# Two attention layers with experts on one Trainium2 core: the maxima's rows split by ScalarE and GpSimd, and contexts of the first three groups copied out by ScalarE and divided by GpSimd

## The chip, the cores and the metric

The kernel runs on one core of a Trainium2 chip. The metric is the device time of one execution in microseconds (us); less is better. The engines are named as in the profile: PE is TensorE (matrix products and transposes), DVE is VectorE, ACT is ScalarE, POOL is GpSimd, SP is SyncE, which issues DMAs here. Each engine runs its own instructions in program order and waits on counting semaphores.

## What is computed

```python
x = L0_attn_a_x                       # 2048 rows of 256 (float32), 16 heads of 16 features
x = x + _L0_attn_a_ref(_layernorm(x), ...)    # causal attention with a bias by distance
x = x + _L0_ffn_ref(_layernorm(x), ...)       # 64 experts, 8 for each row, and a shared one
x = x + _L0_attn_b_ref(_layernorm(x), ...)    # causal attention, keys and values through 64 features
x = x + _L0_ffn_ref(_layernorm(x), ...)

# the core of both attentions, for each head
scores = jnp.where(causal, q @ k.T, NEG)      # (a adds the bias), divided by sqrt(16)
w = jax.nn.softmax(scores, axis=-1)
ctx = w @ v
```

The exact maximum of each row of scores is taken from the scores before their exponentials, as softmax does.

## The kernel before

Four phases follow one another: attention a, experts, attention b, experts. The change lies in the cores of the two attentions, which run from about 60 to 490 us and from 1020 to 1465 us.

The 16 heads are taken in G = 4 groups of four, the 2048 rows in four blocks b of 512 queries. A block (g, b) is one group and one block of queries; groups 0 to 2 go through b = 0 to 3, group 3 through b = 3 to 0. A block of keys j has 128 keys, so that block (g, b) has 4 (b + 1) units (g, b, j), of which the last four, those on the diagonal, need a mask. Block b = 0 has only such units.

For each block the steps are these, with the line of the kernel before and its engine:

- **max**: PE multiplies queries by keys into one of three PSUM banks (the ring `max_banks`, NMAX = 3; L1617, with the diagonal's mask by L1623), and DVE reduces each bank to maxima (L2076 and L2082, `chunk_max`). The last of a block is followed by a reduce to `neg_max` (L2092).
- **turn**: PE transposes `neg_max` into a ring bank, 16 rows of 128 (L1631). DVE casts it to `neg_hi` (L2102) and subtracts that to `neg_lo` (L2104). SP then issues four DMAs (L952) that write both as rows of the operand `Qp`, so that the next product subtracts the maximum itself.
- **qk**: PE multiplies again, into `exp_banks` (L1645), and ACT takes the exponentials to `probs` (L1287); the first qk of a block waits for the four DMAs.
- **pv**: PE multiplies `probs` by the values and a column of ones (L1659), in one PSUM bank for a block. For units on the diagonal POOL first sets the upper triangle of `probs` to zero (affine select, L1125), and the pv waits for that on the semaphore `cut_done`.
- **out**: ACT copies the finished sums to SBUF (L1296).
- **ctx**: PE transposes these sums into a ring bank (L1671); DVE takes the reciprocal of the sums of weights (L2114) and multiplies the 128 x 4 x 64 context by it (L2118).
- In the last group also **turn_ctx** and **project**, the product with the output's weights.

Every max, turn, ctx, turn_ctx and project uses the ring's next bank, so PE may write a bank only when its third last user has been read: DVE counts that in `max_free`, on which `max_bank` in PE waits. `probs` has three buffers (NP), `exp_banks` two.

The order of the work is set by `core_plan`: it simulates all engines with fixed costs in ns, takes at each step the item that could start first, and appends it to `plan`. Each engine then walks that one list and issues its own part of each item, in both layers. The plan is thus one order for all engines. It books the mask of POOL on the clock with the qk of a unit (740 ns), while the code issues that mask when the walk reaches the unit's pv.

## Time and profile before

| | |
|---|---|
| median of 3 runs | 1961.87 us (1959.14 to 1968.58) |
| profiled execution, its time | 1960.69 us |
| profiled execution, its span from first to last instruction | 1958.2 us |
| mean granted clock of TensorE in it | 0.889 of full speed |
| busy in the span: PE, DVE, ACT, POOL | 86%, 74%, 57%, 35% |
| chain that ended last, by engine: PE, DVE, DMA, POOL, issue | 55%, 13%, 11%, 8%, 7% |
| mask, POOL L1125, 128 times | 81.2 us busy, 804.8 us idle before, released by ACT |

Busy time is the time in which an engine executes; a high share doesn't say that others wait for it. The chain is followed back from the last instruction, at each step to what released it, or to the instruction before it on its engine. It can be read over a stretch, as shares by line, or in order of time. "Issue" is time in which an engine waited for nothing that the profile shows. A timeline lists instructions that follow one another as one row with a count; the time in it is from the first's start to the last's end.

### The profile page before, as it was taken

The numbers are of one execution on the slowest core, as the hardware profiler recorded it, in microseconds if no ns is written. First come the engines' busy times: TensorE is split into PE (matmuls) and PEld (weight loads), VectorE is DVE, ScalarE is ACT, GpSimd is POOL, SyncE is SP. The second block draws the span as 40 slices with busy tenths as digits, with TensorE's granted clock in tenths as the row PEclk, the third lists the DMA queues.
The fourth block names the chain that finished last, engine by engine and source line by source line (L and its number), as shares of the span: only waits on it lengthen the run. The fifth ranks groups of instructions, "written<-read, shape, count | busy, mean of one in ns | idle before, by whom it ended". The sixth has DMA issues, their size and how long they took to land.

```text
span 1958.2 us, 36352 instructions
## 1 busy us (share of the span) xinstructions
PE 1685.3 (86%) x12410; PEld 1043.4 (53%) x12410; DVE 1440.4 (74%) x3081; ACT 1115.4 (57%) x1975; POOL 680.2 (35%) x764
## 2 busy tenths in 40 slices
PE   6899999999878789987788999999999787999910
PEld 5545444445556677775334454544446466777710
DVE  5688988887578764886547889898875788558843
ACT  2155757567557677664232547575674676776610
POOL 6000101000247556445660001010012574664466
PEclk9678989889978999999895879898899898999965
DMA  6540120300165656665852203021002555666644
GB/s 234 174 70 2 31 38 12 56 2 2 33 264 164 185 170 197 204 201 182 246 179 58 38 2 56 11 42 26 2 4 73 232 176 178 200 200 203 204 146 118
DMA packets 127905, 225.94 MB, mean 115 GB/s; under 512 B 15364, under 2 KB 91028, under 8 KB 123444
## 3 DMA queue, kind: packets, MB, share of 16 engines
q1 hardware_dynamic: 103152, 156.49, 26.5%
q0 software_dynamic: 24576, 67.14, 12.7%
q8 instruction: 105, 1.72, 0.4%
q14 instruction: 72, 0.59, 0.1%
HBM read 124.20 MB, written 98.84 MB: 114 GB/s over the span
## 4 chain that ended last, share of the span: by engine, by line
PE 55%; DVE 13%; DMA 11%; POOL 8%; issue 7%; ACT 3%; SPq 1%; ACTq 0%; DVEq 0%; POOLq 0%
PE late_banks L1659 14%; PE late_banks L1617 12%; PE exp_banks L1645 8%; PE late_banks L1449 5%; PE exp_banks L1466 5%; POOL ring_t L1043 4%; DMA expert_rows<-outs_t 4%; POOL ring_t L1038 4%; DMA ring_t<-token_rows,index_t 3%; DVE chunk_max_t L2076 3%; DVE inter_t L1957 2%; DMA ring_t<-expert_rows,rows_of_t 2%; PE late_banks L1482 2%; PE late_banks L1623 2%; ACT probs_t L1287 2%
## 5 line engine op out<-in xcount | busy, mean ns | idle before, releaser
L1287 ACT ACTIVATE probs_t<-exp_banks 128x1024 f32<-128x1024 f32 (+3 forms) x640 | 538.8, 896 | 318.7 <-PE exp_banks L1645 316.2
L2076 DVE TENSOR_REDUCE chunk_max_t<-late_banks 128x1 f32<-128x512 f32 (+1 forms) x960 | 601.7, 682 | 98.2 <-PE late_banks L1617 79.6
L1125 POOL TENSOR_SCALAR_AFFINE_SELECT probs_t<-probs_t 128x512 f32<-128x512 f32 x128 | 81.2, 635 | 804.8 <-ACT probs_t L1287 804.8
L1659 PE MATMUL late_banks<-probs_t,values_t 128*32 128x512 f32 (+3 forms) x2560 | 318.2, 572 | 1.9 <-POOL probs_t L1125 1.1
L1449 PE MATMUL late_banks<-tokensT_t,fetched_t 128*128 x2048 | 299.2, 291 | 11.1 <-issue 5.0
L1043 POOL DMA_INDIRECT ring_t<-expert_rows,rows_of_t x256 | 243.3, 950 | 188.1 <-DVE x_sb_t L1975 128.3
L1038 POOL DMA_INDIRECT ring_t<-token_rows,index_t x256 | 248.9, 972 | 139.5 <-PE late_banks L1424 75.7
L1957 DVE TENSOR_TENSOR inter_t<-late_banks,silu_t 64x256 f32<-64x256 f32 x512 | 217.5, 425 | 83.3 <-ACT silu_t L1208 72.5
L1449 PEld LDWEIGHTS late_banks<-tokensT_t,fetched_t 128*128 128x128 f32 x2048 | 255.1, 196 | 42.0 <-issue 23.5
L1617 PE MATMUL late_banks<-contextT_t,Qp_t 50*128 50x512 f32 (+7 forms) x640 | 236.2, 515 | 7.8 <-DVE values_t L2045 2.1
L1466 PE MATMUL exp_banks<-fetched_t,inter_t 64*128 64x128 f32 x2048 | 187.5, 302 | 41.7 <-DVE inter_t L1957 40.6
L1617 PE MATMUL late_banks<-Kp_t,Qp_t 50*128 50x512 f32 (+7 forms) x640 | 215.8, 471 | 2.1 <-DVE chunk_max_t L2076 1.5
L1191 ACT ACTIVATE fetched_t<-weights_t 128x384 f32 x320 | 159.0, 519 | 74.3 <-PE exp_banks L1466 58.6
L1975 DVE SCALAR_TENSOR_TENSOR x_sb_t<-ring_t,row_top_t,x_sb_t 128x256 f32<-128x256 f32 x256 | 122.8, 480 | 98.0 <-DMA ring_t<-expert_rows,rows_of_t 93.7
L1617 PEld LDWEIGHTS late_banks<-contextT_t,Qp_t 50*128 50x128 f32 (+1 forms) x640 | 116.1, 220 | 128.4 <-DVE chunk_max_t L2076 103.5
L1466 PEld LDWEIGHTS exp_banks<-fetched_t,inter_t 64*128 64x128 f32 x2048 | 137.6, 190 | 84.9 <-DVE inter_t L1957 63.9
L1214 ACT ACTIVATE outs_t<-exp_banks 128x512 f32<-128x512 f32 x256 | 150.6, 588 | 42.4 <-PE exp_banks L1466 23.0
L1617 PEld LDWEIGHTS late_banks<-Kp_t,Qp_t 50*128 50x128 f32 (+1 forms) x640 | 103.9, 203 | 131.2 <-DVE chunk_max_t L2076 102.7
L1645 PE MATMUL exp_banks<-Qp_t,contextT_t 52*128 52x512 f32 (+7 forms) x640 | 147.7, 439 | 12.8 <-DMA Qp_t<-neg_lo_t 8.8
L1645 PE MATMUL exp_banks<-Qp_t,Kp_t 52*128 52x512 f32 (+7 forms) x640 | 142.2, 423 | 7.6 <-ACT probs_t L1287 5.3
L1623 PE MATMUL late_banks<-cut_t,ident_t 64*128 64x128 bf16 (+1 forms) x1024 | 128.6, 230 | 0.0
L1947 DVE COPY fetched_t<-weights_t 128x384 f32 x192 | 83.8, 436 | 59.4 <-PE exp_banks L1466 54.7
(225 smaller groups left out, 1851.1 us busy)
## 6 DMA issues: line engine op xcount, KB each, us to landing
expert_rows<-outs_t SPq DMA_DIRECT2D x256, 256.0 KB
weights_t<-in_experts SPq DMA_DIRECT2D x8, 1728.0 KB, 13.9
Qp_t<-q_rows SPq DMA_DIRECT2D x12, 768.0 KB
weights_t<-in_experts SPq DMA_DIRECT2D x4, 2112.0 KB, 9.7
q_rows<-part_hi_t SPq DMA_DIRECT2D x16, 512.0 KB, 3.6
k_rows<-part_hi_t SPq DMA_DIRECT2D x16, 512.0 KB, 4.2
Kp_t<-k_rows SPq DMA_DIRECT2D x8, 768.0 KB
q_rows<-part_lo_t SPq DMA_DIRECT2D x16, 256.0 KB, 4.8
```

The source lines that it names most:

```text
L1038: pool.indirect_dma_start(ring[:, slot, :], None, token_rows[f][:, :], bass.IndirectOffsetOnAxis(ap=index[h][:, n:n + 1], axis=0))\
L1043: pool.indirect_dma_start(ring[:, slot, :], None, expert_rows[f][h][:, :], bass.IndirectOffsetOnAxis(ap=rows_of[:, t, k:k + 1], axis=0))\
L1191: act.activation(fetched[:, n % NFETCH, blk, :], weights[:, bass.ds(fetches[n][blk], EW)], ACT.Copy)\
L1287: act.activation(probs[:, e % NP, 2 * p:2 * p + 2, off:QB], exp_banks[sq % 2][:, :, off:QB], ACT.Exp, scale=D ** -0.5).then_inc(exp_done, 1)
L1449: last = pe.matmul(bank[:, blk * P:(blk + 1) * P], fetched[:, n % NFETCH, blk, k * P:(k + 1) * P], tokensT[:, bass.ds(starts_of[n][blk] + ...
L1466: last = pe.matmul(down_bank(n, side)[:, blk * P:(blk + 1) * P], inter[rows, n % 2, blk * P:(blk + 1) * P], fetched[rows, n % NFETCH, blk, ...
L1617: last = pe.matmul(bank[:, begin:end], Qp[s][rows, p, t * P:(t + 1) * P], Kp[s][rows, p, c * QB:c * QB + end - begin], start=True, stop=c < b)
L1623: last = pe.matmul(bank[:, end - P + a * HALF:end], ident16[rows, a, :], cut16[rows, a, a * HALF:P], start=False, stop=a == 1)
L1645: last = pe.matmul(exp_banks[sq % 2][:, hh, off:QB], Kp[s][rows, p, j * P:(j + 1) * P], Qp[s][rows, p, b * QB + off:(b + 1) * QB], start=T ...
L1659: last = pe.matmul(pv_banks[n % NPV][32 * h:32 * h + 32, off:QB], values[:, j, GH * g + h, :], probs[:, e % NP, h, off:QB], start=(j == 0) ...
L1957: dve.tensor_tensor(inter[side * EI:(side + 1) * EI, n % 2, :], up, silu[0:EI, n % 2, :], ALU.mult)\
L2076: op = dve.tensor_reduce(chunk_max[:, b, p, chunk_row(r), chunk_col(b, r, c)], bank[:, 0:n].rearrange("q (p k) -> q p k", p=len(parts)), A ...
```

## The change

A new rule `by_scalar` is true for every turn and for the contexts of groups 0 to 2. These go to other engines:

- **turn**: ACT copies the transposed maxima twice from the bank, to `neg_hi` (rounded) and to `neg_all`, and then frees the bank. POOL subtracts `neg_lo = neg_all - neg_hi` in SBUF and counts `neg_low`, on which SP's DMAs now wait. DVE has no part.
- **ctx** of groups 0 to 2: ACT copies 128 x 272 numbers (64 features and one sum of weights for 16 rows of heads) to `ctx_turned` and frees the bank. A new plan item **scale** follows when three more ring uses have been planned (SCALE_BEHIND): DVE takes the reciprocal from SBUF to `inv_turned`, and POOL multiplies into `context`. Contexts of group 3 stay with DVE.
- **the ring**: banks are freed by two counts, `max_free` (by DVE) and `max_eased` (by ACT). `slot_freed` says for each use which count and which value; PE's `max_bank` and other waits ask it.
- **the planner**: turns cost ACT 480 and POOL 550 ns in place of 600 of DVE, contexts ACT 420 in place of 720 of DVE, a scale DVE 180 and POOL 1000. The order of all engines follows from these.

There are 32 turns and 24 moved contexts in the two layers. The diff, cut to its core:

```diff
+SCALE_BEHIND = 3
...
+def by_scalar(item):
+
+    return item[0] == "turn" or item[0] == "ctx" and item[1] < G - 1
...
         elif kind == "turn":
             issue = pe = whole(start + TURN)
-            dve = max(dve, pe + SIGNAL) + 600
-            max_bank_free[uses % NMAX] = dve + 50
+            act = max(act, pe + SIGNAL) + 480
+            max_bank_free[uses % NMAX] = act + 50
             uses += 1
-            turned[item[1:]] = dve + ROWS_BACK
+            pool = max(pool, act + 50) + 550
+            turned[item[1:]] = pool + ROWS_BACK
...
         elif kind == "ctx":
             issue = pe = whole(start + CTX)
-            dve = max(dve, pe + SIGNAL) + 720
-            max_bank_free[uses % NMAX] = dve + 50
+            if by_scalar(item):
+                act = max(act, pe + SIGNAL) + 420
+                max_bank_free[uses % NMAX] = act + 50
+                to_scale.append((uses + SCALE_BEHIND, ("scale", *item[1:]), act + 50))
+            else:
+                dve = max(dve, pe + SIGNAL) + 720
+                max_bank_free[uses % NMAX] = dve + 50
+                contexts_at["ctx", item[2]] = dve + 50
...
+        if to_scale and uses > to_scale[0][0]:
+            _, scale, there = to_scale.pop(0)
+            plan.append(scale)
+            dve = max(dve, there) + 180
+            pool = max(pool, dve + 50) + 1000
...
+        def slot_freed(layer, item):
+
+            if by_scalar(item):
+                return max_eased, layer * MS + freed_no[item] + 1
+            return max_free, layer * (MU - MS) + freed_no[item] + 1
...
-                    sp.wait_ge(max_free, layer * MU + mu_of["turn", g, b] + 1)
+                    sp.wait_ge(neg_low, n + 1)
...
+                    if item[0] == "turn":
+                        n = block_no(layer, item[1], item[2])
+                        pool.wait_ge(neg_high, n + 1)
+                        pool.wait_ge(*slot_freed(layer, item))
+                        pool.tensor_tensor(neg_lo[:, n % 2, :], neg_all[:, n % 2, :], neg_hi[:, n % 2, :].bitcast(F32),
+                                           ALU.subtract).then_inc(neg_low, 1)
+                    elif item[0] == "scale":
+                        _, g, b = item
+                        n = scale_no(layer, g, b)
+                        pool.wait_ge(inv_ready, n + 1)
+                        out = context[:, b * TPB:(b + 1) * TPB, g * GH * D:(g + 1) * GH * D]
+                        inv = inv_turned[:, n % 2, :].rearrange("p (t h o) -> p t h o", h=GH, o=1)
+                        pool.tensor_tensor(out.rearrange("p t (h d) -> p t h d", h=GH),
+                                           ctx_turned[:, n % 2, :, 0:D].rearrange("p (t h) d -> p t h d", h=GH),
+                                           inv.broadcast_to([P, TPB, GH, D]), ALU.mult).then_inc(ctx_scaled, 1)
                     if item[0] == "pv" and item[3] >= TPB * item[2]:
...
+                    elif item[0] == "turn":
+                        n = block_no(layer, item[1], item[2])
+                        mu = layer * MU + mu_of[item]
+                        bank = max_banks[mu % NMAX][0:GH * TPB, 0:P]
+                        act.wait_ge(max_product, mu + 1)
+                        if n >= 2:
+                            act.wait_ge(neg_in, 64 * (n - 1))
+                        act.activation(neg_hi[:, n % 2, :], bank, ACT.Copy).then_inc(neg_high, 1)
+                        act.activation(neg_all[:, n % 2, :], bank, ACT.Copy).then_inc(max_eased, 1)
+                    elif item[0] == "ctx" and by_scalar(item):
+                        n = scale_no(layer, item[1], item[2])
+                        mu = layer * MU + mu_of[item]
+                        act.wait_ge(max_product, mu + 1)
+                        if n >= 2:
+                            act.wait_ge(ctx_scaled, n - 1)
+                        act.activation(ctx_turned[:, n % 2, :, :],
+                                       max_banks[mu % NMAX].rearrange("p (t r) -> p t r", r=2 * D)[:, :, 0:D + 1], ACT.Copy)\
+                            .then_inc(max_eased, 1)
...
-                    pe.wait_ge(max_free, n - NMAX + 1)
+                    layer, at = (n - NMAX) // MU, (n - NMAX) % MU
+                    pe.wait_ge(*slot_freed(layer, slot_items[at]))
...
-                        pe.wait_ge(max_free, layer * MU + mu_of["ctx", G - 1, b] + 1)
+                        pe.wait_ge(ctx_scaled, (layer + 1) * SCALES)
+                        pe.wait_ge(*slot_freed(layer, ("ctx", G - 1, b)))
...
-                    elif item[0] == "turn":
+                    elif item[0] == "scale":
+                        n = scale_no(layer, item[1], item[2])
+                        dve.wait_ge(*slot_freed(layer, ("ctx", *item[1:])))
+                        dve.reciprocal(inv_turned[:, n % 2, :], ctx_turned[:, n % 2, :, D]).then_inc(inv_ready, 1)
+                    elif item[0] == "ctx" and not by_scalar(item):
                         _, g, b = item
-                        n = block_no(layer, g, b)
-                        mu = layer * MU + mu_of[item]
-                        bank = max_banks[mu % NMAX][0:GH * TPB, 0:P]
-                        dve.wait_ge(max_product, mu + 1)
-                        if n >= 2:
-                            dve.wait_ge(neg_in, 64 * (n - 1))
-                        dve.tensor_copy(neg_hi[:, n % 2, :], bank).then_inc(neg_high, 1)
-                        dve.wait_ge(neg_high, n + 1)
-                        dve.tensor_tensor(neg_lo[:, n % 2, :], bank, neg_hi[:, n % 2, :].bitcast(F32), ALU.subtract)\
-                            .then_inc(max_free, 1)
-                    elif item[0] == "ctx":
-                        _, g, b = item
-                        n = block_no(layer, g, b)
+                        n = layer * NB + DOWN.index(b)
```

What it moves is shown at the change from block (0, 3) to block (1, 0).

PE there before (L1645 is qk, L1617 max, L1659 pv, L1671 the transposes of ctx (0, 3); the pv of 512 columns is (1, 0, 0), that of 384 is (1, 0, 1)):

```order
L1645 MATMUL exp_banks<-Qp_t,Kp_t 128x256 x2
L1659 MATMUL late_banks<-probs_t,values_t 32x512 x4
L1671 MATMUL late_banks<-ident_t,sums_t 128x128 x4
L1617 MATMUL late_banks<-Kp_t,Qp_t 128x512 x2
L1645 MATMUL exp_banks<-Qp_t,Kp_t 128x256 x2
L1645 MATMUL exp_banks<-Qp_t,Kp_t 128x128 x2
L1659 MATMUL late_banks<-probs_t,values_t 32x384 x4
```

and after (L1723 is qk, L1695 max, L1737 pv, L1749 ctx):

```order
L1723 MATMUL exp_banks<-Qp_t,Kp_t 128x256 x2
L1695 MATMUL late_banks<-Kp_t,Qp_t 128x512
L1737 MATMUL late_banks<-probs_t,values_t 32x512 x4
L1749 MATMUL late_banks<-ident_t,sums_t 128x128 x4
L1695 MATMUL late_banks<-Kp_t,Qp_t 128x512
L1723 MATMUL exp_banks<-Qp_t,Kp_t 128x256 x2
L1695 MATMUL late_banks<-Kp_t,Qp_t 128x512
L1723 MATMUL exp_banks<-Qp_t,Kp_t 128x128 x2
L1695 MATMUL late_banks<-Kp_t,Qp_t 128x512
L1737 MATMUL late_banks<-probs_t,values_t 32x384 x4
```

Maxima stand between the other items: three between the context and pv (1, 0, 1), where two stood.

DVE at the same place before, with its waits (late_banks0 and late_banks1 are PSUM tiles, the ring's banks among them; the reciprocal and the multiply are those of ctx (0, 3)):

```order
L2076 TENSOR_REDUCE chunk_max_t<-late_banks1 128x1 [waits max_product]
L2076 TENSOR_REDUCE chunk_max_t<-late_banks0 128x1 [waits max_product] x2
L2076 TENSOR_REDUCE chunk_max_t<-late_banks1 128x1 [waits max_product]
L2114 RECIPROCAL inv_den_t<-late_banks0 128x16 [waits inv_done,max_product]
L2118 TENSOR_TENSOR context_t<-late_banks0,inv_den_t 128x4x64 [waits inv_done]
L2076 TENSOR_REDUCE chunk_max_t<-late_banks0 128x1 [waits max_product]
L2076 TENSOR_REDUCE chunk_max_t<-late_banks1 128x1 [waits max_product]
```

and after (the last three reduces ahead of the reciprocal are those of the three maxima behind the context):

```order
L2155 TENSOR_REDUCE chunk_max_t<-late_banks1 128x1 [waits max_product]
L2155 TENSOR_REDUCE chunk_max_t<-late_banks0 128x1 [waits max_product]
L2155 TENSOR_REDUCE chunk_max_t<-late_banks1 128x1 [waits max_product]
L2155 TENSOR_REDUCE chunk_max_t<-late_banks0 128x1 [waits max_product]
L2176 RECIPROCAL inv_turned_t<-ctx_turned_t 128x16 [waits max_eased]
L2155 TENSOR_REDUCE chunk_max_t<-late_banks0 128x1 [waits max_product]
L2155 TENSOR_REDUCE chunk_max_t<-late_banks1 128x1 [waits max_product]
```

The reciprocal now reads SBUF and stands three reduces later; the multiply has left DVE.

POOL in the first part of the attention before, with its waits (52 masks in a row are those of all blocks up to the last but one):

```order
L1108 CAST w_post_t<-w_post_raw_t 128x512 [waits wpost_in,ident_ready]
L1110 TENSOR_TENSOR w_post_t<-w_post_raw_t,w_post_t 128x512 [waits wpost_split]
L1114 TENSOR_TENSOR x_sb_t<-x_sb_t,bias_rows_t 128x4096 [waits bias_in]
L1125 AFFINE_SELECT probs_t<-probs_t 128x4x128 [waits exp_done] x52
L981 TENSOR_SCALAR var_eps_t<-mean_var_t 128x4 [waits aggr_done]
```

and after, from the turns of (0, 3), (1, 0) and (1, 1) on (the five masks are the four of block (0, 3) and that of unit (1, 0, 0); the first multiply is the scale of (0, 3), the second that of (1, 0)):

```order
L1168 TENSOR_TENSOR neg_lo_t<-neg_all_t,neg_hi_t 16x128 [waits max_eased,neg_high] x3
L1184 AFFINE_SELECT probs_t<-probs_t 128x4x128 [waits exp_done] x5
L1176 TENSOR_TENSOR context_t<-ctx_turned_t,inv_turned_t 128x4x64 [waits inv_ready]
L1184 AFFINE_SELECT probs_t<-probs_t 128x4x128 [waits exp_done] x3
L1176 TENSOR_TENSOR context_t<-ctx_turned_t,inv_turned_t 128x4x64 [waits inv_ready]
L1168 TENSOR_TENSOR neg_lo_t<-neg_all_t,neg_hi_t 16x128 [waits max_eased,neg_high]
L1184 AFFINE_SELECT probs_t<-probs_t 128x4x128 [waits exp_done] x4
```

The scale of (0, 3) stands between the masks of units (1, 0, 0) and (1, 0, 1), with a wait for DVE's reciprocal; the same holds for (1, 3) and block (2, 0).

## Rows read from the trace of the kernel before

**Rows 1.** Section 1 of the page: busy us of each engine, share, instructions

```profile
PE 1685.3 (86%) x12410; PEld 1043.4 (53%) x12410; DVE 1440.4 (74%) x3081; ACT 1115.4 (57%) x1975; POOL 680.2 (35%) x764
```

**Rows 2.** Chain of waits, shares by line: 60 to 490, then 176 to 262

```profile
by line: PE late_banks L1659 30.2%; PE late_banks L1617 25.7%; PE exp_banks L1645 16.7%; DVE chunk_max_t L2076 6.6%; PE late_banks L1623 3.8%; DMA Qp_t<-neg_lo_t 2.5%; ACT probs_t L1287 2.3%; SPq L952 2.1%; issue 1.7%; DMA k_rows<-part_lo_t
...
by line: PE late_banks L1659 38.6%; PE late_banks L1617 30.6%; PE exp_banks L1645 20.4%; ACT probs_t L1287 2.9%; PE late_banks L1623 2.8%; PE late_banks L1671 2.0%; DVE chunk_max_t L2076 1.5%; PE late_banks L1631 0.8%; ACT sums_t L1296 0.7%
```

**Rows 3.** Chain in order of time, 120 to 134: start us, us, what

```profile
122.43 0.17 DVE inv_den_t L2114
...
122.63 0.42 DVE context_t L2118
...
127.27 0.26 DVE neg_max_t L2092
...
127.67 0.39 PE late_banks L1631
...
128.72 0.20 DVE neg_hi_t L2102
...
128.94 0.29 DVE neg_lo_t L2104
```

**Rows 4.** Waits, 60 to 470: engine, what waited for, us, times, longest

```profile
PEld exp_banks L1645 <- DMA Qp_t<-neg_lo_t: 9.9, 7, 4.8
```

**Rows 5.** Timeline, 216 to 220: start us, us, engine, what [idle before, releaser]

```profile
216.94 0.63 POOL L1125 TENSOR_SCALAR_AFFINE_SELECT probs_t<-probs_t 128x512 f32<-128x512 f32 x1 [1.26 <-ACT probs_t L1287]
...
217.81 0.50 PE L1617 MATMUL late_banks<-Kp_t,Qp_t 50*128 50x512 f32 x2
...
217.91 0.26 DVE L2114 RECIPROCAL inv_den_t<-late_banks 128x16 f32<-128x16 f32 x1 [0.83 <-PE late_banks L1671]
...
218.21 0.42 DVE L2118 TENSOR_TENSOR context_t<-late_banks,inv_den_t 128x256 f32<-128x256 f32 x1
...
218.42 0.85 PE L1659 MATMUL late_banks<-probs_t,values_t 128*32 128x384 f32 x8
...
218.55 3.08 DVE L2076 TENSOR_REDUCE chunk_max_t<-late_banks 128x1 f32<-128x512 f32 x5
219.13 0.63 POOL L1125 TENSOR_SCALAR_AFFINE_SELECT probs_t<-probs_t 128x512 f32<-128x512 f32 x1 [1.55 <-ACT probs_t L1287]
```

**Rows 6.** Groups by line: engine, names, shapes, count, busy us, mean ns, idle

```profile
L1201 ACT ACTIVATE tokensT_t<-late_banks 128x256 f32<-128x256 f32 x256 | 90.7, 376 | 47.2 <-PE late_banks L1424 45.8
...
L1125 POOL TENSOR_SCALAR_AFFINE_SELECT probs_t<-probs_t 128x512 f32<-128x512 f32 x128 | 81.2, 635 | 804.8 <-ACT probs_t L1287 804.8
...
L1009 POOL TENSOR_TENSOR x_sb_t<-x_sb_t,outs_t 128x512 f32<-128x512 f32 x16 | 25.1, 1567 | 2.4 <-ACT outs_t L1153 2.0
...
L1296 ACT ACTIVATE sums_t<-late_banks 128x512 f32<-128x512 f32 x32 | 19.4, 605 | 36.4 <-PE late_banks L1659 36.4
...
L1016 POOL TENSOR_TENSOR inter_t<-ring_t 128x256 f32<-128x256 f32 x16 | 14.3, 893 | 36.9 <-ACT ring_t L1165 36.9
L2118 DVE TENSOR_TENSOR context_t<-late_banks,inv_den_t 128x256 f32<-128x256 f32 x32 | 13.6, 424 | 1.1
...
L2104 DVE TENSOR_TENSOR neg_lo_t<-late_banks,neg_hi_t 16x128 fp32r<-16x128 f32 x32 | 8.9, 278 | 1.1
...
L2102 DVE CAST neg_hi_t<-late_banks 16x128 fp32r<-16x128 f32 x32 | 8.7, 271 | 6.5 <-PE late_banks L1631 6.5
...
L2114 DVE RECIPROCAL inv_den_t<-late_banks 128x16 f32<-128x16 f32 x32 | 8.1, 253 | 35.7 <-PE late_banks L1671 35.7
```

**Rows 7.** Windows: stretch, us, PE PEld DVE ACT POOL, PEclk, DMA, GB/s

```profile
681.30:684.10 2.80, 0.00 (x0) 0.00 (x0) 0.84 (x2) 1.76 (x5) 0.00 (x0) 1.00 0.24 83
684.20:687.50 3.30, 3.20 (x16) 2.68 (x16) 2.48 (x6) 0.96 (x3) 0.00 (x0) 0.50 0.53 179
```

**Rows 8.** Timeline, 488 to 492, columns as in Rows 5

```profile
490.73 0.63 POOL L1125 TENSOR_SCALAR_AFFINE_SELECT probs_t<-probs_t 128x512 f32<-128x512 f32 x1 [1.30 <-ACT probs_t L1287]
...
491.51 0.85 PE L1659 MATMUL late_banks<-probs_t,values_t 128*32 128x384 f32 x8
```

More of the change, by code:

```diff
@@ L162, in core_plan @@
     pv_bank_free = 0.0
+    to_scale = []
     def width(b, j):
@@ L533, in build @@
         inv_den = tile("inv_den", [P, 2, TPB * GH], F32, core)
+        neg_all = tile("neg_all", [GH * TPB, 2, P], F32, core)
+        ctx_turned = tile("ctx_turned", [P, 2, TPB * GH, D + 1], F32, core)
+        inv_turned = tile("inv_turned", [P, 2, TPB * GH], F32, core)
         core.close()
@@ L760, in build, with wait_slots, scale_no @@
         MU = len(mu_of)
+        slot_items = list(mu_of)
+        freed_no = {}
+        for item in slot_items:
+            freed_no[item] = sum(by_scalar(i) == by_scalar(item) for i in freed_no)
+        MS = sum(by_scalar(item) for item in slot_items)
+        def slot_freed(layer, item):
+            if by_scalar(item):
+                return max_eased, layer * MS + freed_no[item] + 1
+            return max_free, layer * (MU - MS) + freed_no[item] + 1
+        def wait_slots(engine, layers):
+            engine.wait_ge(max_free, layers * (MU - MS))
+            engine.wait_ge(max_eased, layers * MS)
+        SCALES = (G - 1) * NB
+        def scale_no(layer, g, b):
+            return layer * SCALES + BLOCKS.index((g, b))
         PV = len(e_of) // 2
@@ L1687, in attention @@
                         bank = max_bank(layer * MU + mu_of[item])
-                        pe.wait_ge(max_free, layer * MU + mu_of["turn_ctx", 2 * i // TPB, KC - 1] + 1)
+                        pe.wait_ge(*slot_freed(layer, ("turn_ctx", 2 * i // TPB, KC - 1)))
                         pe.wait_ge(wpost_split, 2 * (layer + 1))
@@ L1692, in attention @@
                 router(layer, 1)
-                pe.wait_ge(max_free, (layer + 1) * MU)
+                wait_slots(pe, layer + 1)
             pe.wait_ge(ident_ready, 1)
@@ L2084, in attention @@
                         if number == len(bank_items(b)) - 1:
-                            dve.wait_ge(max_free, mu + 1)
+                            dve.wait_ge(*slot_freed(layer, item))
                             if bn >= 2:
@@ L2121, in attention @@
                         if (g, b) == BLOCKS[-1]:
-                            dve.wait_ge(max_free, layer * MU + mu_of["project", TPB - 1] + 1)
+                            dve.wait_ge(*slot_freed(layer, ("project", TPB - 1)))
                             statistics(phase, 1)
@@ L2141, in attention @@
                         if i % 2:
-                            dve.wait_ge(max_free, mu + 1)
+                            dve.wait_ge(*slot_freed(layer, item))
                             if i // 2 != 1:
```

8 lines of the change are left out of this document (5 added, 3 removed).

## The prediction, made before the changed kernel had run

> **What bounds the kernel now.** The change touches only the two attention cores, so the whole-page shares come first and the chain of waits in those stretches second. Over the span PE is busy 86%, DVE 74%, ACT 57% and POOL 35% [rows 1]. That DVE is three quarters busy says nothing on what a DVE instruction is worth; the chain does. In attention a (60 to 490 us) PE's three lines, the probability product L1659, the score product for maxima L1617 and the score product for exps L1645, hold 72.6% of the chain and DVE's reduce L2076 only 6.6%. In a long stretch of whole blocks (176 to 262) PE holds 89.6% by the same three lines and DVE 1.5% [rows 2]. DVE's share gathers at the heads of blocks, where maxima of a new block must be reduced before its scores may start; the chain there runs through the context's reciprocal and multiply and then through a row of reduces to the turn of the maxima [rows 3]. So the reader is to see two regimes: in the stretches PE's order is what costs, and a PE instruction that waits is lost time; at a few heads DVE is the bound.
>
> **What goes off DVE.** The 32 turns take two DVE steps each, 8.7 + 8.9 = 17.6 us. Of 32 contexts 24 lose reciprocal and multiply from DVE, 24/32 x (8.1 + 13.6) = 16.3 us, and get back 24 reciprocals of at most 0.25 us each, 6.1 us [rows 6]. Relief: 17.6 + 16.3 - 6.1 = 27.8 us of DVE's 1440. It counts only where DVE is on the chain.
>
> By the Trainium skill (Perfetto Trace Analysis, Optimizing Scalar/DVE Operations) work should leave a saturated VectorE for ScalarE or even GpSimd, with the warning that GpSimd shares a read port with VectorE, so that the second move may not help. By the rule taken whole, all 27.8 us would come back, the first rival's floor below; the trace shows 1.5% of the chain on DVE in the stretch, so I do not take it. By the warning DVE's reduces would lengthen; no row here shows that.
>
> **Heads.** Where a context stands in a DVE-bound head, 0.17 + 0.42 us [rows 3] leave the chain and a reciprocal of about 0.2 comes in: -0.4. I count that at two heads of each layer, those of blocks (0, 2) and (0, 3): 4 x 0.4 = **-1.6**. At the head of (0, 1) the scale of the first context stands on POOL ahead of the turn's subtract, which gives the gain back. At the heads of group 1 and 2 the new plan issues the last probability product two maxima earlier, so that two more reduces (2 x 0.62, rows of five in 3.08 us [rows 5]) remain in the head against 0.4 + 0.5 gained: nothing.
>
> **Turns.** Before, from neg_max (ends 127.53) to neg_lo (ends 129.23) it takes 1.70 us: PE 0.39, one reduce more, then the cast and subtract on DVE [rows 3]. After: PE as before to 128.05; two ScalarE copies of 128 columns, by the line through 0.376 us for 256 columns and 0.605 for 512 about 0.26 each; one POOL subtract, by the line through 0.893 (256 columns) and 1.567 (512) about 0.56 [rows 6]. That gives 128.05 + 0.52 + 0.56 = 129.13 and two hand-overs: equal. Ends: +-0.3 on the seven or so turns of each layer that PE waits for behind SP's four DMAs [rows 4], so 0 (-4 to +4); I take **0**. The DMA issues themselves and SP's place do not change; SP waits for POOL's count where it waited for DVE's.
>
> **ScalarE.** It gains 2 x 0.26 in 32 turns and about 0.39 us (0.376 plus 16 columns) in 24 contexts, 26 us. Queued behind them are exps, for which PE waits two units later; ACT's exps hold 2.9% of the chain in the stretch [rows 2], and PE itself makes no score during a turn (0.39) or a context. I take **0** and keep +1 as an end. If that cover were gone it is the third rival.
>
> **POOL: a wait that is new.** POOL had only the masks (affine selects, 0.635 us each [rows 6]) in the core. Now it runs a scale, which waits for DVE's reciprocal, and it runs in the order of the plan. The plan books the mask with the scores but the code issues it at its probability product, so the planner does not see what follows: at the first block of groups 1 and 2 (block 0, where already the first units are diagonal and need a mask) the scale of (0, 3), or (1, 3), stands on POOL between the masks of the first and the second unit. Behind it queue three masks, and PE, which runs in order, waits for them in the second product. The place is at 218.42 [rows 5], where PE starts that product; its mask had ended at 217.57 (216.94 + 0.63). After, step by step:
> - The context's product is followed on PE by a maximum, which ends as now at about 218.31 (217.81 + 0.50).
> - The plan holds the reciprocal back by three ring uses, so DVE first runs three reduces of 0.616 (3.08 over 5): 220.16.
> - Reciprocal 0.2: 220.36. Multiply on POOL: no row shows it; the nearest is 0.893 for a two-tensor operation of 128 x 256, ends 0.635 (the mask) and 1.567 (twice the columns) [rows 6]. 221.25 with 0.893, as that has the same shape.
> - Mask 0.635: 221.89, with two hand-overs 222.0.
> - PE would be ready at 218.42 and one maximum more (0.25): 218.7. It waits **3.3 us**.
> Ends: 220.16 + 0.17 + 0.64 + 0.63 = 221.6, that is 2.9; 220.16 + 0.25 + 1.57 + 0.64 = 222.6 against 218.5, that is 4.1. In this stretch PE is the chain, so the wait is lost. Two per layer, and both layers walk the same plan: 4 x 3.3 = **+13.2** (11.6 to 16.4). The other scales stand ahead of masks whose products are far off, since a block beyond the first begins with undivided units.
>
> **The clock after such a wait.** In the trace a stretch of 2.8 us without a matmul was followed by 3.3 us at a granted clock of 0.50 (1.2 GHz of 2.4) with PE 3.2 us busy [rows 7]. If each of the four waits brings that, half of 3.3 is lost at most, 1.65; PE may also be granted its full clock through it, 0. I take 1.0: **+4** (0 to 6.6).
>
> **The last group.** Turn (3, 0)'s subtract now stands on POOL ahead of the mask of a product that starts at 491.51, 0.15 us after its mask ends at 491.36 [rows 8]. The subtract waits for PE's turn and two copies, so the mask comes about 1.0 later: **+2** in two layers (0 to 2.6).
>
> **Sum.** The profiled execution took 1960.7 us with a span of 1958.2; the median of the runs shown is 1961.9, 1.2 above it, and I work on the former. 1960.7 - 1.6 + 13.2 + 4 + 2 = **1978**.
>
> **Rivals.**
> 1. Faster: POOL's wait is hidden, because the reciprocal comes sooner than I reckon or PE has other work, and relief counts at all block heads. In seven heads per layer 0.55 for the turn and 0.42 for the context: 14 x 0.97 = 13.6, **1947**; with the whole 27.8, 1933. It decides if the mask ends before 218.7, so 3.3 us sooner. For it: 6.6% of the chain on DVE [rows 2]; against: three reduces stand in DVE's order ahead of the reciprocal.
> 2. No change: the wait is there at its low end, 4 x 2.9 = 11.6, without a slower clock, and the heads give 13.6 back: 1960.7 + 11.6 - 13.6 + 2 = **1961**. For it: turns and contexts do stand in the heads [rows 3]; against: neg_max must still wait for the same reduces.
> 3. Slower by ScalarE: its 26 us fall in the chain, because each copy delays an exp for which PE waits: 1960.7 + 26 = **1987**. Against: ACT is busy 57% [rows 1] and holds 2.9%.
>
> **How the numbers follow.** Forecast 0.55 (1970 to 1986), rival 1 0.12, rival 2 0.25, rival 3 0.08. The high end of all terms is 1960.7 - 1.6 + 16.4 + 6.6 + 2.6 + 1 = 1986, with rival 3 within 1988; down to 1957 the range takes in rival 2. What is left out is rival 1 and some tails, 0.2. A measurement of this kernel can tell about 0.5%, 9.8 us, from no change: 1952 to 1972. Slower: 0.55 less 0.05 of it below 1972, and 0.08: 0.58. Same: 0.25 + 0.05 + 0.01 = 0.31. Faster: 0.11.
>
> **What would show it.** In the profile after: four waits of PE's probability product on POOL's mask, near 3.3 us each, about 219 to 222, and at the first block of group 2, and again in attention b; POOL's multiply idle before it, released by DVE's reciprocal; after each wait slices with a granted clock of 0.50; DVE's busy time near 1413, POOL's near 719 (24 x 0.89 + 32 x 0.56 = 39 more), ACT's near 1141. If the waits are under 2 us, the step with the three reduces is wrong; if PE waits for ACT's exps at contexts and turns, rival 3 holds; if heads shrink by over 0.5 us each, rivals 1 or 2.

## The result, and the profile after

The changed kernel takes 2015.8 us (median of 10 runs, 1999.5 to 2034.7) against 1968.3 us of the kernel before (10 runs): ratio 1.023, interval 1.0188 to 1.0272. The forecast was 1978, so the sign is right and the size is not: 17 us were forecast and about 47 came. The profiled execution took 2016.6 us, its span is 2014.1 us, and TensorE's mean granted clock fell from 0.889 to 0.869. The profiled execution of the kernel before (1960.7) lies near the low end of that kernel's runs (1959.1 to 1986.0), so the two profiles differ by 56 us, some 8 more than the medians; sizes are therefore taken from ratios where there are any.

The first part of the page answers to [rows 1]:

```profile
PE 1725.9 (86%) x12410; PEld 1060.0 (53%) x12410; DVE 1414.0 (70%) x2993; ACT 1137.0 (56%) x2063; POOL 708.0 (35%) x820
```

DVE has lost 26.4 us (27.8 were reckoned), POOL gained 28 and ACT 22. But PE, with the same 12410 products, is busy 40.6 us longer: the same products take longer. The forecast had that only as a small term. The chain of attention a (60 to 515) is as before in kind, with DVE's reduce at 5.7% against 6.6% [rows 2]:

```profile
by line: PE late_banks L1737 30.8%; PE late_banks L1695 27.6%; PE exp_banks L1723 16.9%; DVE chunk_max_t L2155 5.7%; PE late_banks L1701 3.9%; DMA Qp_t<-neg_lo_t 2.1%; issue 1.7%; SPq L996 1.7%; DMA k_rows<-part_lo_t 1.6%; PE late_banks L17
```

The groups by line price the new operations:

```profile
L1176 POOL TENSOR_TENSOR context_t<-ctx_turned_t,inv_turned_t 128x256 f32<-128x256 f32 x24 | 14.8, 619 | 166.5 <-DVE inv_turned_t L2176 166.5
...
L1168 POOL TENSOR_TENSOR neg_lo_t<-neg_all_t,neg_hi_t 16x128 fp32r<-16x128 f32 x32 | 14.3, 448 | 292.0 <-ACT neg_all_t L1367 292.0
...
L1374 ACT ACTIVATE ctx_turned_t<-late_banks 128x272 f32<-128x272 f32 x24 | 9.5, 397 | 20.0 <-PE late_banks L1749 19.7
...
L1366 ACT ACTIVATE neg_hi_t<-late_banks 16x128 fp32r<-16x128 f32 x32 | 8.3, 260 | 83.9 <-PE late_banks L1709 83.9
...
L1367 ACT ACTIVATE neg_all_t<-late_banks 16x128 f32<-16x128 f32 x32 | 8.0, 249 | 0.0
...
L2176 DVE RECIPROCAL inv_turned_t<-ctx_turned_t 128x16 f32<-128x16 f32 x24 | 5.8, 243 | 0.0
```

The timeline of the changed kernel at block (1, 0), the place of [rows 5]:

```profile
216.28 0.40 ACT L1374 ACTIVATE ctx_turned_t<-late_banks 128x272 f32<-128x272 f32 x1 [0.74 <-PE late_banks L1749]
...
216.71 1.89 DVE L2155 TENSOR_REDUCE chunk_max_t<-late_banks 128x1 f32<-128x512 f32 x3 [0.81 <-PE late_banks L1695]
...
218.52 0.24 DVE L2176 RECIPROCAL inv_turned_t<-ctx_turned_t 128x16 f32<-128x16 f32 x1
218.84 0.62 POOL L1176 TENSOR_TENSOR context_t<-ctx_turned_t,inv_turned_t 128x256 f32<-128x256 f32 x1 [4.99 <-DVE inv_turned_t L2176]
219.41 1.22 POOL L1184 TENSOR_SCALAR_AFFINE_SELECT probs_t<-probs_t 128x512 f32<-128x512 f32 x2
...
220.19 1.48 PE L1737 MATMUL late_banks<-probs_t,values_t 128*32 128x384 f32 x8 [2.96 <-POOL probs_t L1184]
```

The reader sees the forecast's chain link by link: the copy is ready at 216.68, but three reduces come first, then the reciprocal, the multiply, the mask, and PE has stood still for 2.96 us. The same wait stands at block (2, 0) and twice in attention b (2.97, 2.96, 2.96). In PE's waits from 60 to 2000 us the four stand in this row (us in all, times, longest), with two of 1.35 us that follow below; the kernel before waits 1.1 us in all there:

```profile
PE late_banks L1737 <- POOL probs_t L1184: 15.9, 10, 3.0
```

What comes after it is new. Windows of the kernel before, of the changed one and, in the third fence, of an experiment below in which only that wait is gone (columns as in [rows 7]):

```profile
220.30:234.00 13.70, 13.70 (x130) 7.30 (x129) 12.38 (x24) 11.32 (x13) 1.23 (x2) 1.00 0.01 2
```

```profile
217.30:220.10 2.80, 0.00 (x0) 0.00 (x0) 1.46 (x4) 0.41 (x2) 1.26 (x3) 1.00 0.00 0
220.30:234.00 13.70, 13.70 (x89) 7.91 (x88) 6.64 (x10) 6.90 (x8) 0.97 (x2) 0.50 0.01 1
```

```profile
220.30:234.00 13.70, 13.70 (x136) 7.77 (x135) 11.59 (x21) 11.17 (x16) 2.48 (x4) 1.00 0.00 1
```

After the wait TensorE is granted 1.2 GHz (0.50) for 13.7 us. PE is busy all that time in all three kernels, but it gets 89 products done where the others get 130 and 136. At the rate of the third, 13.7 x (1 - 89/136) = 4.7 us are lost, more than the wait itself; that is an estimate, since the three windows don't hold the same products. The stretches at 0.50 that begin within 2 us of the ends of the four waits last 13.7, 3.4, 17.1 and 13.7 us; at these places the kernel before has none. Summed over the whole trace, all stretches at 0.50 make 437 us before and 530 after; the expectations below call that the half-clock total.

The other wait that was forecast, for the mask behind turn (3, 0), answers to [rows 8]:

```profile
516.65 0.44 POOL L1168 TENSOR_TENSOR neg_lo_t<-neg_all_t,neg_hi_t 16x128 fp32r<-16x128 f32 x1 [2.04 <-ACT neg_all_t L1367]
517.06 1.21 POOL L1184 TENSOR_SCALAR_AFFINE_SELECT probs_t<-probs_t 128x512 f32<-128x512 f32 x2
...
517.83 0.85 PE L1737 MATMUL late_banks<-probs_t,values_t 128*32 128x384 f32 x8 [1.35 <-POOL probs_t L1184]
```

It costs 1.35 us in each layer. In this execution PE's product runs at 2.4 GHz behind it (0.85 us, as in [rows 8]); in other kernels with the same wait the clock fell behind it, as is shown below.

### The profile page after: what moved, and what is told of

The parts are those of the page before. It is cut to its first block, busy times and chain, and to the rows that moved or that the text cites. A ratio compares the mean times of both kernels' runs of the same rounds, so it can differ in the third digit from the quotient of the medians.

```text
span 2014.1 us, 36442 instructions
## 1 busy us (share of the span) xinstructions
PE 1725.9 (86%) x12410; PEld 1060.0 (53%) x12410; DVE 1414.0 (70%) x2993; ACT 1137.0 (56%) x2063; POOL 708.0 (35%) x820
## 4 chain that ended last, share of the span: by engine, by line
PE 61%; DVE 12%; DMA 9%; issue 7%; POOL 6%; ACT 3%; SPq 1%; DVEq 0%; ACTq 0%; POOLq 0%
PE late_banks L1737 15%; PE late_banks L1695 13%; PE exp_banks L1723 8%; PE late_banks L1526 7%; PE exp_banks L1543 7%; POOL ring_t L1087 4%; DMA ring_t<-expert_rows,rows_of_t 3%; DMA ring_t<-token_rows,index_t 3%; DVE inter_t L2036 3%; DVE chunk_max_t L2155 2%; PE late_banks L1501 2%; PE late_banks L1701 2%; PE late_banks L1559 2%; DMA expert_rows<-outs_t 2%; DVE hot_t L1857 1%
## 5 line engine op out<-in xcount | busy, mean ns | idle before, releaser
L1737 PE MATMUL late_banks<-probs_t,values_t 128*32 128x512 f32 (+3 forms) x2560 | 335.8, 601 | 16.2 <-POOL probs_t L1184 15.9
L1695 PE MATMUL late_banks<-contextT_t,Qp_t 50*128 50x512 f32 (+7 forms) x640 | 236.4, 518 | 11.5 <-DVE chunk_max_t L2155 4.1
L1695 PE MATMUL late_banks<-Kp_t,Qp_t 50*128 50x512 f32 (+7 forms) x640 | 226.8, 495 | 3.9 <-DVE chunk_max_t L2155 3.0
L1695 PEld LDWEIGHTS late_banks<-contextT_t,Qp_t 50*128 50x128 f32 (+1 forms) x640 | 113.4, 221 | 138.7 <-DVE chunk_max_t L2155 103.7
L1695 PEld LDWEIGHTS late_banks<-Kp_t,Qp_t 50*128 50x128 f32 (+1 forms) x640 | 108.0, 215 | 145.7 <-DVE chunk_max_t L2155 90.0
L1723 PE MATMUL exp_banks<-Qp_t,contextT_t 52*128 52x512 f32 (+7 forms) x640 | 158.1, 457 | 9.4 <-DMA Qp_t<-neg_lo_t 8.6
L1723 PE MATMUL exp_banks<-Qp_t,Kp_t 52*128 52x512 f32 (+7 forms) x640 | 151.3, 444 | 7.8 <-ACT probs_t L1346 4.7
## 6 DMA issues: line engine op xcount, KB each, us to landing
weights_t<-in_experts SPq DMA_DIRECT2D x8, 1728.0 KB, 13.7
```

Of the source, the lines that this page charges most:

```text
L1695: last = pe.matmul(bank[:, begin:end], Qp[s][rows, p, t * P:(t + 1) * P], Kp[s][rows, p, c * QB:c * QB + end - begin], start=True, stop=c < b)
L1723: last = pe.matmul(exp_banks[sq % 2][:, hh, off:QB], Kp[s][rows, p, j * P:(j + 1) * P], Qp[s][rows, p, b * QB + off:(b + 1) * QB], start=T ...
L1737: last = pe.matmul(pv_banks[n % NPV][32 * h:32 * h + 32, off:QB], values[:, j, GH * g + h, :], probs[:, e % NP, h, off:QB], start=(j == 0) ...
```

## The experiments

Theory A: the four waits and the half clock behind them are most of the loss. Theory B: the waits cost only their own 12 us, and the clock falls because of the new order and the turns' new way. Theory C: the turns' way over three engines makes the loss.

**Only POOL's order.** In the changed kernel the two scales that stand ahead of masks are held until the masks of the next block are issued:

```diff
                     if item[0] == "scale":
+                        if item[2] == NB - 1 and item[1] < G - 2:
+                            held = item
+                        else:
+                            scale(item)
...
+                        if held is not None and b == 0 and j == TPB - 1:
+                            scale(held)
```

> The changed kernel, with POOL's scales of (0, 3) and (1, 3) held until the four masks of the next block have been issued; nothing else moves. Theory A (the four waits of PE for POOL's mask and the half clock that follows each are most of the loss): the waits of 2.96 us are gone, and so are the stretches at 1.2 GHz that begin at 220, 333, 1220 and 1333 us, 48 us in all; 2014 - 12 - 24 = about 1978 us of span, ratio to the kernel before 1.005 to 1.012. Theory B (the waits cost only their own 12 us, and the half clock comes from the new order and the turns' new way at the heads): the half-clock total stays near 530 us, span about 2002, ratio 1.016 or more.

Measured: 1973.0 us, ratio 1.0025 (0.999 to 1.006), under the 1.005 to 1.012 of theory A; half-clock total 466 us. Moving two instructions of POOL per layer gives 0.0205 x 1968 = 40 us back. The waits were 4 x 2.96 = 11.8 of that, so some 28 us more went with them. Where they stand is read from the traces, as the time from the start of the first probability product of a block (g, 0) to that of the last one of the block after it, (g, 1) (us):

| from, to | before | changed | scales held |
|---|---|---|---|
| a (1, 0), (1, 1) | 24.17 | 32.88 | 24.09 |
| a (2, 0), (2, 1) | 24.16 | 28.49 | 24.10 |
| b (1, 0), (1, 1) | 24.18 | 33.73 | 24.12 |
| b (2, 0), (2, 1) | 24.18 | 32.74 | 24.09 |

The four places grow by 31.2 us against the kernel before, 11.8 of it waiting and 19.4 the slow clock behind the waits, 4.8 for each. The other 9 or so of the 28 stand elsewhere. In these two profiles, whose spans differ by 39.8, two later heads of attention a take 12.6 us more in the changed kernel than with the scales held (51.6 against 44.5 from the first probability product of block (2, 3) to that of (3, 3), and 45.0 against 39.5 from there to (3, 2)), as their stretches at 0.50 are longer: 30.7 us from 384 on against 13.7, and 20.5 from 442 on against 10.2. The rest of the trace is some 4 us shorter. That these two go with the waits is not shown. Theory A holds for the four places, and B falls.

**Only the wait, in the kernel before.** The mask of the second unit of (1, 0) and (2, 0) is repeated, nothing else:

```diff
+                        for _ in range(AGAIN if b == 0 and j == 1 and g in (1, 2) else 0):
+                            again += 1
+                            pool.affine_select(out=triangle, in_=triangle, compare_op=ALU.is_ge, fill=0.0, base=0,
+                                               pattern=[[0, GH], [1, P]], channel_multiplier=-1).then_inc(cut_again, 1)
+                            pool.wait_ge(cut_again, again)
```

> The kernel before, with the mask of the second unit of blocks (1, 0) and (2, 0) issued six times more (the same triangle set to zero again), so that POOL gives it free some 4 us later and PE's product waits about 3 us, four times in all. Theory A: each wait is followed by 10 us or more at 1.2 GHz, so 12 + 20 to 28 us: ratio to the kernel before 1.015 to 1.02. Theory B: the waits alone, 12 us: ratio about 1.006, half-clock total as before, near 437 us.

Measured with AGAIN = 6: 2006.7 us, ratio 1.0188 (1.0162 to 1.0213). The timeline and the window behind the first wait:

```profile
217.96 4.15 POOL L1130 TENSOR_SCALAR_AFFINE_SELECT probs_t<-probs_t 128x512 f32<-128x512 f32 x6 [1.26 <-ACT probs_t L1295]
...
222.95 1.46 PE L1667 MATMUL late_banks<-probs_t,values_t 128*32 128x384 f32 x8 [3.45 <-POOL probs_t L1133]
```

```profile
223.10:236.80 13.70, 13.70 (x91) 7.89 (x85) 7.24 (x11) 6.85 (x8) 0.93 (x2) 0.50 0.01 1
```

Four waits of 3.45 us, 13.8 us in all, cost 37 us (0.0188 x 1970), without anything of the change. In the measure of the table the four places take 33.1, 33.1, 36.9 and 33.0 us, together 39.4 more than before: 13.8 of waiting and 25.6 of slow clock, which is all of the loss. The half clock belongs to the wait.

**Each half of the change alone.** `by_scalar` is true for contexts only, or for turns only, and what it leaves goes by DVE as before:

```diff
-    return item[0] == "turn" or item[0] == "ctx" and item[1] < G - 1
+    return item[0] == "ctx" and item[1] < G - 1
...
+    return item[0] == "turn"
```

> Only the contexts of groups 0 to 2 are moved to ScalarE and GpSimd; the turns stay on DVE as before. Theory A: the scale still stands ahead of the masks at blocks (1, 0) and (2, 0), so the four waits of about 3 us and their half clock are there: ratio 1.015 to 1.02. Theory C (the turns' new way over three engines makes the loss): ratio under 1.008.

Contexts only: 2006.0 us, ratio 1.017 (1.0134 to 1.0205), with four waits of 2.96.

> Only the turns are moved to ScalarE and GpSimd; all contexts stay on DVE as before, and there is no scale. Theory A: no wait for POOL's mask but that behind turn (3, 0), 1.35 us in each layer: ratio 0.998 to 1.006. Theory C: ratio 1.012 or more.

Turns only: 1977.2 us, ratio 1.0013 (0.9981 to 1.0044), with the two waits of 1.35 behind turn (3, 0) alone. Theory C falls.

**Shorter waits.** First in the change itself, then by fewer repeats:

```diff
-SCALE_BEHIND = 3
+SCALE_BEHIND = 0
```

> The changed kernel with SCALE_BEHIND = 0: the reciprocal stands on DVE right behind the context's copy in place of three reduces later; POOL's order is the same, the scale still ahead of the mask. If the three reduces make the length of the wait (my step), it falls from 2.96 by 3 x 0.62 to about 1.1 us. If a wait of that length brings no half clock, as the one of 1.35 behind turn (3, 0) seems to bring none, ratio 1.002 to 1.006; if each wait brings it whatever its length, 1.014 or more.

```profile
224.73 0.25 DVE L2176 RECIPROCAL inv_turned_t<-ctx_turned_t 128x16 f32<-128x16 f32 x1 [0.80 <-ACT ctx_turned_t L1374]
225.07 0.62 POOL L1176 TENSOR_TENSOR context_t<-ctx_turned_t,inv_turned_t 128x256 f32<-128x256 f32 x1 [3.19 <-DVE inv_turned_t L2176]
225.64 1.23 POOL L1184 TENSOR_SCALAR_AFFINE_SELECT probs_t<-probs_t 128x512 f32<-128x512 f32 x2
226.42 0.85 PE L1737 MATMUL late_banks<-probs_t,values_t 128*32 128x384 f32 x8 [1.18 <-POOL probs_t L1184]
```

The wait is 1.18 us (1.1 expected), so the three reduces made its length. Ratio 1.0068 (1.0034 to 1.0101), just above the 1.002 to 1.006 expected without a half clock: 13 us, of which the waits, 4 x 1.18 and 2 x 1.35, are 7.4. In the profile three of the four waits have no half clock behind them and take 25.9 us in the measure of the table; the last has 10.2 us of it and takes 30.2. Both waits of 1.35 us have 6.8 us at 0.50 behind them here, which the expectation, going by the changed kernel's trace, took for nothing.

> The kernel before with four masks more in place of six at the same four units: a wait of PE of 3.45 less 2 x 0.68 = about 2.1 us. The wait itself costs 8.4 us in all; with a half clock after each as behind 3.45 us, ratio 1.013 to 1.018; without, 1.003 to 1.006.

> The kernel before with two masks more: a wait of about 0.7 us, four times, 2.8 us in all. Without a half clock ratio 1.000 to 1.003; with one after each, 1.010 or more.

Four masks: waits of 2.06 us, ratio 1.0105 (1.0067 to 1.0142), under what a half clock behind each was to cost and over what none was. The four windows behind the waits, in order:

```profile
216.60:230.00 13.40, 13.40 (x129) 7.38 (x129) 11.11 (x21) 9.82 (x12) 1.05 (x2) 1.00 0.01 1
320.30:331.90 11.60, 11.60 (x89) 7.11 (x81) 7.02 (x11) 6.82 (x8) 0.89 (x2) 0.56 0.01 1
1195.40:1209.00 13.60, 13.60 (x92) 8.23 (x85) 7.24 (x11) 6.85 (x8) 0.79 (x2) 0.50 0.00 1
1308.10:1321.70 13.60, 13.60 (x90) 7.81 (x91) 7.24 (x11) 6.85 (x8) 1.01 (x2) 0.50 0.00 1
```

Three of four fell. Two masks: waits of 0.65 us, ratio 0.9973 (0.9948 to 0.9999), no slower than before, and none fell. In the profiled executions a wait of 0.65 was followed by a half clock in 0 of 4 cases, 1.18 in 1, 2.06 in 3, 2.96 and 3.45 in 4 (2.96 in both kernels that have it). The wait of 1.35 in the last group stands in six of the kernels, the changed one among them, and a half clock begins within 2.1 us of its end in 6 of 12 cases; in the ten kernels in which PE does not wait at that product, in 0 of 20.

**Masks early.** POOL issues each mask where the planner books it, at the unit's second score product:

```diff
-                    if item[0] == "pv" and item[3] >= TPB * item[2]:
-                        _, g, b, j, _ = item
+                    if item[0] == "qk" and item[4] == 1 and item[3] >= TPB * item[2]:
+                        _, g, b, j, _, _ = item
```

> The changed kernel, with POOL's masks issued where the planner books them, at the second score product of a unit, in place of at its probability product. That takes the masks of units (1, 0, 1) and (2, 0, 1) ahead of the scales and those of the last group ahead of turn (3, 0). Theory A: neither the waits of 2.96 us nor those of 1.35 us, half-clock total under 470 us, ratio 0.995 to 1.003, some 3 us under the kernel with only the scales held. Theory B: ratio 1.012 or more.

1975.3 us, ratio 1.0006 (0.9972 to 1.0039). In both layers together PE waits 1.7 us for masks, in place of 15.9. So with every new wait gone the change is worth nothing that can be measured, although DVE has 26 us less to do.

**Is it the standing still?** In the changed kernel PE issues ten products more while it waits, first with 48 rows in one half of the array, then with all 128 rows:

```diff
+                        if b == 0 and j == 1 and g in (1, 2):
+                            spare = max_bank(layer * MU + ring)
+                            for _ in range(FILLERS):
+                                pe.matmul(spare[:, :], Qp[g % 2][rows, 0, 0:P], Kp[g % 2][rows, 0, 0:QB],
+                                          start=True, stop=True)
...
+                                pe.matmul(spare[:, :], w_post[:, 0, 0, 0:P], w_post[:, 0, :, :].rearrange("p k e -> p (k e)"),
+                                          start=True, stop=True)
```

> The changed kernel; at each of the four places PE issues ten score products more (into the bank that the next maximum writes anew), while it waits for POOL's mask. The wait for the mask stays, only PE is busy in it for some 2.5 us. Theory A, sharpened (the half clock follows because PE stands still, not because of what it waits for): no stretch at 1.2 GHz begins at the four places, the 12 us of waits stay: ratio 1.006 to 1.012. If the half clock comes whatever PE does there: 1.02 or more.

A miss for theory A as sharpened: 2019.9 us, ratio 1.023 (1.0205 to 1.0255). The ten products keep PE busy, and in attention a the clock falls at their end all the same (341 us is like 228), in attention b it does not:

```profile
228.80:231.30 2.50, 2.49 (x10) 1.75 (x10) 1.22 (x3) 0.17 (x1) 1.20 (x3) 0.99 0.00 0
231.30:245.00 13.70, 13.68 (x89) 8.01 (x88) 6.64 (x10) 6.91 (x8) 1.24 (x3) 0.50 0.01 1
...
1228.20:1230.70 2.50, 2.48 (x10) 1.76 (x10) 1.23 (x3) 0.18 (x1) 1.19 (x3) 1.00 0.00 0
1230.80:1244.50 13.70, 13.70 (x132) 7.33 (x132) 9.85 (x17) 10.84 (x14) 1.77 (x3) 1.00 0.01 3
```

So PE need not stand still for the clock to fall at these places.

> As the run in which PE issues ten products more at each of the four places, but each filler now has all 128 rows and 128 columns of the array (the output's weights by themselves, 512 columns) in place of 48 rows in one half. In that run the half clock began right at the end of fillers that had kept PE busy for 2.54 us, so being busy as the profile counts it was not enough. If it matters how much of the array a product fills, the half clock does not follow now: ratio 1.006 to 1.012, profiled half-clock total under 490 us. If no product at that place keeps the clock (so that it falls for something else, as the wait's mere place): 1.02 or more.

1997.2 us, ratio 1.0108 (1.0071 to 1.0144), and none of the four places falls:

```profile
228.00:230.70 2.70, 2.57 (x13) 1.81 (x13) 1.33 (x3) 0.29 (x2) 1.28 (x3) 1.00 0.00 0
230.70:244.00 13.30, 13.30 (x130) 7.13 (x130) 9.85 (x17) 10.43 (x13) 1.77 (x3) 1.00 0.01 1
```

The product behind the fillers starts at 230.68, no earlier than the mask allows (the first of the masks ends at about 230.6). In the measure of the table each of the four places takes 27.1 us, 3.0 more than with the scales held, and that is the wait alone; in the changed kernel they took 28.5 to 33.7. So where the clock did not fall the wait's own time is all that is left of the loss, and the rest was the clock. By the ratios the kernel takes 24 us (0.0122 x 1970) less than the changed one, and as much less than the run with 48 rows. Between these two runs, whose code differs only in the fillers (their shape and what they read) and in a wait for the weights, the four places make 11.4 us in the profiles, by the two that fell; where the rest lies is not shown. The column of PE's busy time doesn't tell the two kinds of filler apart. Whether their shape makes the difference, or the numbers that they read, no run separates.

The Trainium skill (TensorE: Matmul & The Clock Gate, HAM oscillation — how this bites in real kernels) describes a kernel in which each wait for a transfer lets the clock fall, so that the next tile starts slowly. The runs agree for waits for a mask of 2.96 us, behind which it fell in 8 of 8 cases. That it can also fall behind a PE busy for 2.49 us of 2.50 is shown by the first window with 48 rows.

**The heads.** At block heads the kernel before runs at 0.50 too, for 10.2 to 23.9 us each. Four kernels tried to prevent that where seven or more maxima follow one another (`paced`): each maximum's product issued twice, in the kernel before and in the changed one with early masks; and a filler of 128 rows ahead of such products in the kernel before, of 512 columns or of 256:

```diff
-                        for p, r, c in parts:
+                        for p, r, c in parts * (2 if item in paced else 1):
...
+                        if item in paced:
+                            pe.wait_ge(wpost_split, 2 * (layer + 1))
+                            pe.matmul(bank[:, :], w_post[:, 0, 0, 0:P], w_post[:, 0, :, :].rearrange("p k e -> p (k e)"),
+                                      start=True, stop=True)
```

> The kernel before, with every score product for maxima issued twice where seven or more of them follow one another with no other product between (the heads of blocks, where DVE's reduces of about 0.64 us pace PE, whose product takes about 0.25). Theory A, carried over: PE thinly busy at the heads is what brings the 13.7 us at 1.2 GHz there (124 to 138, 165 to 182 and so on, ten such stretches), so a PE kept busy gives up to 10 x 13.7 x 0.4 = 50 us back: ratio 0.975 to 0.99. If the doubled products lengthen the heads themselves, 1.00 or more.

> The changed kernel with the masks at the scores and with the same doubled products at the heads. Theory A: as the kernel before with doubled products, 0.975 to 0.99, and less DVE work at the heads now counts if PE's clock no longer hides it: a few us under that. If the relief of DVE is worth nothing: the same as that kernel.

> The kernel before with one filler of all 128 rows and 512 columns ahead of each full score product for maxima where seven or more maxima follow one another (84 in all), into the bank that the product then writes anew. Theory A with what the full-row fillers showed: PE keeps 2.4 GHz at those heads (124 to 138, 165 to 182, 421 to 432 and the same in attention b), and 6 stretches of some 13.7 us give back up to 6 us each: ratio 0.982 to 0.995. If a filler and a product take more than DVE's reduce (0.64 us), the heads get longer: 1.00 or more.

> As the run before it, but a filler of 256 columns (about 0.13 us at 2.4 GHz) ahead of every score product in those rows of maxima, those with the diagonal's mask too (210 in all). If 256 columns are enough to keep the clock: ratio 0.98 to 0.995. If they are not, the fillers run at 1.2 GHz and the ratio is 1.00 to 1.01.

None brought the gain hoped for: 1.0244 (1.0218 to 1.0271), 1.0298 (1.0269 to 1.0326), 1.016 (1.0115 to 1.0205) and 1.0585 (1.0551 to 1.062), the last outside both of its ranges. Stretches at 0.50 still stand at the heads in all four profiles (of 6.8 to 34.1 us in the first). In the third, PE and DVE at the head of block (0, 2), two timelines (engines apart):

```profile
128.27 0.79 PE L1623 MATMUL late_banks<-w_post_t 128*128 128x512 f32 x1
129.00 0.79 PE L1629 MATMUL late_banks<-contextT_t,Qp_t 50*128 50x512 f32 x1
129.72 0.80 PE L1623 MATMUL late_banks<-w_post_t 128*128 128x512 f32 x1
```

```profile
135.62 0.69 DVE L2088 TENSOR_REDUCE chunk_max_t<-late_banks 128x1 f32<-128x512 f32 x1 [0.75 <-PE late_banks L1629]
137.07 0.69 DVE L2088 TENSOR_REDUCE chunk_max_t<-late_banks 128x1 f32<-128x512 f32 x1 [0.76 <-PE late_banks L1629]
```

The clock had fallen at 125.7, ahead of the first filler at 128.27, so filler and product take 0.72 us each from start to start, and a maximum comes every 1.45 us where DVE needs 0.69: now DVE waits for PE. Why the other three are slower is not shown. What a head without a half clock would be worth, and whether less work on DVE would count there, stays open.

## Why the prediction was wrong

- **What bounds the kernel** was right: PE is the bound in the stretches, and 26 us less on DVE bring nothing that can be measured (1.0006 and 1.0025 where the waits are gone). The first rival (13.6 to 27.8 us gained) falls with that, and so does the rule of the Trainium skill taken whole (Perfetto Trace Analysis, Optimizing Scalar/DVE Operations): its condition is a saturated VectorE, and in the trace of before, with VectorE busy for 74% of the span and 1.5% of the chain in the stretch [rows 2], taking work from it gained nothing that can be measured. DVE's reduces of 128 x 512, which the warning in the prediction would have lengthened, take 682 ns on average in both kernels.
- **POOL's wait** was right in place, mechanism and number: 2.96 us against 3.3 (2.9 to 4.1), four times. POOL's multiply took 0.62, the low end, in place of 0.89, and that is most of the difference. PE was ready at 217.23 (220.19 - 2.96) in place of 218.7, but what comes ahead of it is earlier by about as much: the three reduces start at 216.71 in place of 218.31. When an execution reaches this block differs by more than that between kernels whose PE has the same order (its first probability product starts at 214.6 here and at 218.7 with the scales held).
- **The clock after such a wait** is the step that failed: +4 (0 to 6.6) was forecast, 1.0 for each wait and at most 1.65. The four places lost 19.4 us by it, 4.8 each, and by the ratios some 28 went with the waits. The fall itself was reckoned with; the length of the slow stretch was mis-sized. The price was taken from a window of the expert phase, 3.3 us at 0.50 [rows 7], and half of that was made the upper bound. Behind these four waits the stretches last 3.4 to 17.1 us. The trace of before has stretches of that length at its own heads in attention; no row of the forecast used them:

```profile
124.50:138.00 13.50, 12.30 (x39) 5.40 (x39) 11.41 (x21) 3.87 (x4) 0.00 (x0) 0.50 0.05 15
```

- **The last group**: 2 x 1.35 = 2.7 us against 2, without the slow clock that followed this wait in half of the cases; no term had that. **ScalarE and turns**: copies of 0.26, 0.25 and 0.40 us against 0.26, 0.26 and 0.39, a subtract of 0.45 against 0.56; with turns alone moved the ratio is 1.0013, and that includes the 2.7 us of waits. PE's waits for ACT's exps in attention a were 1.4 us in all before and are 0.3 now, so the third rival falls. **Heads**: -1.6 is too little to be told apart in the runs.
- With the measured sizes, the four places and the last group make 31.2 + 2.7 = 33.9 of 47 us. The 13 that are left are not shown to belong to a term; in the profiles the two later heads with longer stretches at 0.50 take 13.4 us more than before, and by which way is open. The second rival had no slower clock either, and its 13.6 us given back at the heads show in no run.

## What to carry to other kernels

In a kernel like this one, price a wait of TensorE as the wait plus the clock behind it (here 2.96 and 4.8 us), and take the length of the slow stretch from a stretch of the same phase, not from any place where 0.50 stands. When an engine off the critical path gets a second kind of work, look in its program order for what the bound engine waits for and for what stands ahead of it: here the planner booked the mask at the scores while the code issued it at the product, and moving two instructions was worth 2%. Relief of an engine with a high busy share was better judged by that engine's share of the chain in the stretch, here 1.5%: it gained nothing that could be measured.

## What the runs showed of the hardware that was not expected

Ten products of 48 rows that kept PE busy for 2.49 of 2.50 us were followed by 13.7 us at 1.2 GHz at two of four places; ten of 128 rows and 128 columns, which took 2.55 us in the same places, at none. A stretch at 1.2 GHz went on for 13.7 us although PE was busy in every part of it. POOL's multiply of 128 x 256 numbers, with one operand of 128 x 16 broadcast, took 0.62 us, where another operation of POOL on 128 x 256 takes 0.89 [rows 6].
